# Vision-transformer layer: scores from one stacked matmul, regrouped between SBUF partitions, and f16 parts taken after the regrouping

**Trace summary.** One profiled execution on the slowest core, in us unless ns is written; L12 is line 12 of the kernel. 1 busy time (PEld: TensorE's weight loads), 2 busy tenths in 40 slices (PEclk: granted clock), 3 DMA queues, 4 the chain that ended last, 5 costly groups with the idle time before them and its releaser, 6 DMA issues. The chain is left out here.

```text
span 4580.7 us, 161481 instructions
## 1 busy us (share of the span) xinstructions
PE 4205.8 (92%) x63217; PEld 2676.4 (58%) x63217; DVE 3482.5 (76%) x7338; ACT 3173.0 (69%) x5128; POOL 2954.2 (64%) x1966
## 2 busy tenths in 40 slices
PE   7860799999999999999999999999999999959997
PEld 4540466666666665666566656666666666636665
DVE  6668688878878887888788878887888788736664
ACT  1210688777778787888788877877788778736663
POOL 1125577777777776777677767777777777725555
PEclk9985899999999999999999999999999999969998
DMA  3440200110011001010100010001000100038874
GB/s 112 122 125 9 62 21 21 30 33 22 23 30 31 21 21 40 22 24 21 40 21 21 23 40 22 23 21 40 21 21 22 42 22 21 22 102 195 195 186 108
DMA packets 397500, 228.39 MB, mean 50 GB/s; under 512 B 251671, under 2 KB 365256, under 8 KB 396120
## 3 DMA queue, kind: packets, MB, share of 16 engines
q1 hardware_dynamic: 362776, 188.16, 15.7%
q0 software_dynamic: 28608, 33.86, 3.8%
q10 hardware_dynamic: 6016, 5.08, 0.4%
HBM read 125.95 MB, written 96.28 MB: 49 GB/s over the span
## 5 line engine op out<-in xcount | busy, mean ns | idle before, releaser
L957 POOL TENSOR_TENSOR p_s_l<-p_dd,p_s_h 128x1024 f16<-128x1024 f32 x512 | 1101.0, 2150 | 772.8 <-DVE p_s_h L1175 771.4
L1084 ACT ACTIVATE p_p<-p_ps_a,p_st 128x512 f32<-128x512 f32 x1024 | 705.2, 689 | 695.1 <-DVE p_st L1184 655.2
L959 POOL TENSOR_TENSOR p_s_l<-p_gg,p_s_h 128x1024 f16<-128x1024 f32 x512 | 1100.7, 2150 | 43.2 <-ACT p_gg L1051 40.0
L1399 PE MATMUL p_ps_d<-p_keys,p_q_bd 128*32 128x512 f16 x12288 | 787.9, 391 | 25.4 <-DMA p_keys<-parts_d 24.4
L1179 DVE TENSOR_REDUCE p_mx<-p_ps_a 128x1 f32<-128x512 f32 x1024 | 698.9, 683 | 121.7 <-PE p_ps_a L1420 115.7
L1399 PE MATMUL p_ps_g<-p_keys,p_q_bd 128*32 128x512 f16 x12288 | 759.8, 382 | 0.0
L1227 DVE COPY p_pt<-p_ps_t 128x1024 f32<-128x1024 f32 x512 | 622.2, 1215 | 39.1 <-PE p_ps_t L1442 39.1
L1168 DVE TENSOR_TENSOR p_s_l<-p_ps_d,p_s_h 128x1024 f16<-128x1024 f32 x512 | 622.1, 1215 | 14.8 <-ACT p_s_h L1041 14.5
L1420 PE MATMUL p_ps_a<-p_s_h,p_mix_h 64*64 64x512 f16 x6144 | 609.3, 385 | 13.3 <-issue 12.9
L1420 PE MATMUL p_ps_a<-p_s_h,p_mix_l 64*64 64x512 f16 x6144 | 598.1, 376 | 0.0
L1399 PEld LDWEIGHTS p_ps_g<-p_keys,p_q_bd 128*32 128x32 f16 x12288 | 452.0, 137 | 220.0 <-issue 9.7
(11 more groups left out here) (218 smaller groups left out, 5707.8 us busy)
## 6 DMA issues: line engine op xcount, KB each, us to landing
p_wt<-weights_d SPq DMA_DIRECT2D x78, 512.0 KB, 4.0
p_rows<-sorted_d SPq DMA_DIRECT2D x39, 520.0 KB, 6.5
p_q_bd<-parts_d SPq DMA_DIRECT2D x512, 32.0 KB, 2.2
all_h<-p_hc SPq DMA_DIRECT2D x64, 128.0 KB, 2.1
v_d<-p_vs SPq DMA_DIRECT2D x64, 128.0 KB, 2.0
parts_d<-p_qt_hi SPq DMA_DIRECT2D x32, 256.0 KB, 3.2
parts_d<-p_qt_lo SPq DMA_DIRECT2D x32, 256.0 KB, 3.6
p_piece<-in_w SPq DMA_DIRECT2D x64, 128.0 KB, 2.3
```

The source lines that it names most:

```text
L957: nc.gpsimd.tensor_tensor(s_l[:, k, 1], dd[:], s_h[:, k, 1], ALU.subtract).then_inc(rl_done.sem, 1)
L959: nc.gpsimd.tensor_tensor(s_l[:, k, 2], gg[:], s_h[:, k, 2], ALU.subtract).then_inc(gl_done.sem, 1)
L1084: nc.scalar.activation(p[:, g % 2, x], ps_a[:, x], ACT.Exp, scale=1 / MX, bias=st[:, 0, g, x:x + 1], accum_out=st[:, 1, g, x:x + 1]).then_ ...
L1399: last_mm = pe.matmul(ps[c * 32:(c + 1) * 32, mh], q_bd[:, g // 4, kind * 4 + qp * 2 + hq].rearrange("p h m -> p (h m)")[:, 2 * (g % 4) + ...
```

**Old kernel.**

| | before |
| --- | --- |
| time, median of three | 4580.22 us |
| the profiled execution's own time | 4582.62 us |
| its span | 4580.7 us |
| busy over the span: PE, DVE, ACT, POOL | 92%, 76%, 69%, 64% |
| DVE, low part of the dots from PSUM (L1168), mean of one | 1215 ns |
| DVE, high part of the squares from SBUF (L1175), mean of one | 696 ns |
| ACT, square or copy of a step's scores from PSUM (L1037, L1041, L1047, L1051), mean of one | 1011 to 1048 ns |

**Reference program.**

```python
qkv = (x @ w_qkv.T + b_qkv).reshape(b, n, 3, h, hd).transpose(2, 0, 3, 1, 4)
q, k, v = (qkv[0], qkv[1], qkv[2])
qgr, _ = jnp.linalg.qr(q)
kgr, _ = jnp.linalg.qr(k)
attn_grass = jnp.einsum('bhnd,bhmd->bhnm', qgr, kgr) ** 2 * grassman_scale
dots = jnp.einsum('bhnd,bhmd->bhnm', q, k)
attn_eucl = dots * scale
attn_riem = dots ** 2 * riem_scale
a = jnp.concatenate([attn_eucl, attn_riem, attn_grass], axis=1)   # 24 maps
a = batch_norm(a)                                                 # per map, with given statistics
a = jnp.einsum('oc,bcnm->bonm', conv_w, a) + conv_b[None, :, None, None]
a = jax.nn.softmax(a, axis=-1)
out = jnp.einsum('bhnm,bhmd->bhnd', a, v)
out = out.transpose(0, 2, 1, 3).reshape(b, n, c)
return out @ w_proj.T + b_proj
```

**Modification.** Queries and keys are stacked on 96 partitions as high, low, high against high, high, low, so that one matmul gives the sum of the three part products. The scores come out with the head on the partitions; 8 transfers per step move them within SBUF to the layout in which heads of a query lie together. The dots are copied and the second squares taken on the way out of PSUM; after the regrouping the dots and second squares are split into f16 parts, and the squares of the dots are taken in fp32 and mixed with fp32 weights. Orthonormal queries are made in the attention stage, two groups of 24 small matmuls per block, instead of passing through DRAM. Scores run five steps ahead through one shared PSUM tile, the mixed maps have two buffers, and the residual rows are kept in DRAM.

```diff
-                    for mh in range(2):
-                        for n, (qp, kp) in enumerate(((0, 0), (0, 1), (1, 0))):
-                            for x in range(2):
-                                for hq in range(2):
-                                    c = x * 2 + hq
-                                    last_mm = pe.matmul(ps[c * 32:(c + 1) * 32, mh],
-                                                        q_bd[:, g // 4, kind * 4 + qp * 2 + hq].rearrange("p h m -> p (h m)")[:, 2 * (g % 4) + x::8],
-                                                        keys[:, hq, kp, mh * 512:(mh + 1) * 512], start=(n == 0), stop=(n == 2))
...
+                for mh in range(2):
+                    for i in range(4):
+                        last_mm = pe.matmul(ps_s[i * HD:(i + 1) * HD, mh], q_s[:, g // 4, kind, g % 2 * 4 + i, g // 2 % 2 * HD:(g // 2 % 2 + 1) * HD],
+                                            keys[:, g % 2 * 4 + i, mh * 512:(mh + 1) * 512], start=True, stop=True)
...
-                for n, (kind, w, f) in enumerate(((0, mix_h, s_h), (0, mix_l, s_h), (1, mix_h, s_h), (1, mix_l, s_h), (2, mix_h, s_h),
-                                                  (2, mix_l, s_h), (0, mix_h, s_l), (1, mix_h, s_l), (2, mix_h, s_l))):
...
+                for n, (w, f) in enumerate(((mix_h[:, 0], high[:, 0]), (mix_l[:, 0], high[:, 0]), (mix_h[:, 2], high[:, 1]), (mix_l[:, 2], high[:, 1]),
+                                            (mixer[:, 1].rearrange("p o n -> p (o n)"), dd[:, k]), (mix_h[:, 0], low[:, 0]), (mix_h[:, 2], low[:, 1]))):
...
+            def gather(blk, g, free):
+
+                t, pb, slot = g % 4, g // 2 % 2, g % 2
+                if not slot:
+                    sp.wait_ge(d_out.sem, d_out.done(blk * NG + g + 1))
+                    sp.sem_inc(pass_s, 1)
+                    sp.wait_ge(g_out.sem, g_out.done(blk * NG + g + 1))
+                    sp.sem_inc(pass_s, 1)
+                if free:
+                    sp.wait_ge(mix_mm.sem, mix_mm.done(blk * NG + g - 4))
+                    sp.sem_inc(pass_s, 1)
+                for i in range(4):
+                    for hq in range(2):
+                        sp.dma_start(by_query[hq * 4 + i::H, t], by_head[i * HD + slot:(i + 1) * HD:2, pb, hq]).then_inc(turned_in[t].sem, 16)
...
+                for kind in range(2):
+                    nc.gpsimd.tensor_tensor(f_l[:, k, kind], by_query[:, t, kind], f_h[:, k, kind], ALU.subtract).then_inc(fl_done.sem, 1)
...
+                nc.scalar.copy(by_head[:, pb, hq, 0], ps_s[:]).then_inc(d_out.sem, 1)
...
+                nc.scalar.activation(by_head[:, pb, hq, 1], ps_s[:], ACT.Square, scale=GX).then_inc(g_out.sem, 1)
...
+                nc.scalar.activation(dd[:, k], by_query[:, t, 0], ACT.Square).then_inc(dd_done.sem, 1)
...
+                for kind in range(2):
+                    nc.vector.tensor_copy(f_h[:, k, kind], by_query[:, t, kind]).then_inc(fh_done.sem, 1)
```

More of the change, by code:

```diff
@@ L421, in orthonormal_operands @@
         LAG = 2
-        PAIRS = [slice(2, 6), slice(6, 10), slice(10, 14), slice(14, 16)]
+        PAIRS = [slice(n * 4, n * 4 + 4) for n in range(4)]
         g = m.sb("g", [P, HD, HD])
@@ L455, in orthonormal_operands @@
         stored = m.count("stored", 16)
-        q_in = m.count("q_in", 16 * 4)
-        inv_in = [m.count(f"inv_in{n}", 16 * 4) for n in range(2)]
+        inv_in = m.count("inv_in", 16 * 4)
         pair_mm = m.count("pair_mm")
@@ L479, in _ @@
             sp.wait_ge(stored.sem, 16)
[L480 to L489, removed]
+            for h in range(4):
+                sp.dma_start(rte[h * HD:(h + 1) * HD, :, h * HD:(h + 1) * HD], dr["inv"][h]).then_inc(inv_in.sem, 16)
+            sp.wait_ge(pair_lo.sem, pair_lo.done(3))
+            for j, part in enumerate((0, 0, 1)):
+                for i in range(4):
+                    sp.dma_start(pm_all[j * HD:(j + 1) * HD, 0:B * CK, i], parts[i * HD:(i + 1) * HD, :, part, i * HD:(i + 1) * HD]
+                                 ).then_inc(stores.sem, 16)
             sp.wait_ge(stores.sem, stores.done(0))
@@ L635, in pair, with attention @@
                 last.then_inc(pair_mm.sem, 1)
[L637 to L649, removed]
+            pe.wait_ge(inv_in.sem, inv_in.done(0))
             for n, pairs in enumerate(PAIRS):
-                pe.wait_ge(lo_o.sem, lo_o.done(n))
-                pair(n + 1, pairs)
-def attention(nc, a, dr, hs, late, out):
+                pair(n, pairs)
+def attention(nc, a, dr, pm_all, late, out):
     with ExitStack() as ctx:
@@ L758, in attention @@
         pj_mm = m.count("pj_mm")
-        dh_done = m.count("dh_done")
+        d_out = m.count("d_out")
+        g_out = m.count("g_out")
+        turned_in = [m.count(f"turned_in{t}", 16 * H) for t in range(4)]
         dd_done = m.count("dd_done")
[L761 to L765, removed]
+        fh_done = m.count("fh_done", 2)
+        fl_done = m.count("fl_done", 2)
+        h_in = m.count("h_in", 16)
         mix_gate = m.ctx.enter_context(nc.semaphore("p3_mix_gate"))
@@ L835, in keys_of @@
-            def keys_of(b):
[L836 to L856, removed]
@@ L858, in new_of @@
-            def new_of(b, nb, blk):
-                col = sp.snap(nb * P) if not isinstance(nb, int) else nb * P
-                sp.wait_ge(new_lo.sem, new_lo.done(blk))
-                sp.sem_inc(pass_s, 1)
-                for pr in range(2):
-                    for part in range(2):
-                        sp.dma_start(dr["q_new"][ds(b, 1), pr, :, part, :, ds(col, P)], q_new[pr * 64:(pr + 1) * 64, part]
-                                     ).then_inc(new_out.sem, 16)
+                for j, part in enumerate((0, 1, 0)):
+                    sp.dma_start(q_s[j * HD:(j + 1) * HD, hf, 0], dr["queries"][ds(b, 1), part, :, :, ds(col, 64)]).then_inc(q_in[hf].sem, 16)
@@ L867, in piece_of @@
+            def keys_of(b):
+                for j, part in enumerate((0, 0, 1)):
+                    sp.dma_start(keys[j * HD:(j + 1) * HD], dr["keys"][ds(b, 1), part]).then_inc(k_in.sem, 16)
             def piece_of(b, r):
                 sp.dma_start(piece[:], a["w12"][ds(b, 1), ds(r, 1)].rearrange("e r p n -> (e r p) n")).then_inc(piece_in.sem, 16)
-            def behind(b, r, blk):
-                sp.wait_ge(h_done.sem, h_done.done(blk))
-                sp.sem_inc(pass_s, 1)
-                sp.dma_start(out[blk if isinstance(blk, int) else ds(blk, 1)], hs[:, ds(blk, 1), :]).then_inc(out_set.sem, 16)
-                sp.wait_ge(piece_lo.sem, piece_lo.done(blk))
-                sp.sem_inc(pass_s, 1)
-                sp.dma_start(dr["weight_pieces"][ds(b, 1), ds(r, 1)], parts[:]).then_inc(piece_out.sem, 16)
@@ new lines, in work @@
+            def work(b, nb, blk, follow, first=False, enter=False, last=False):
+                if isinstance(blk, int):
+                    blk0, blk1 = blk - 1, blk + 1
+                else:
+                    blk0, blk1 = sp.snap(blk - 1), sp.snap(blk + 1)
+                for g in range(NG):
+                    if g == 0 and not last:
+                        sp.wait_ge(g_mm.sem, g_mm.done(blk * NG + 3))
+                        sp.sem_inc(pass_s, 1)
+                        queries(*follow, 0)
+                    if g == 2 and not last:
+                        sp.wait_ge(g_mm.sem, g_mm.done(blk * NG + 7))
+                        sp.sem_inc(pass_s, 1)
+                        if isinstance(follow[1], int) and follow[1] == 0:
+                            keys_of(follow[0])
+                        queries(*follow, 1)
+                    if not (last and g >= 4):
+                        gather(*((blk, g + 4) if g < 4 else (blk1, g - 4)), True)
+                    if g == 1:
+                        piece_of(b, nb)
+                    if g == 2 and enter:
+                        sp.wait_ge(pv_mm.sem, pv_mm.done(blk - 1))
+                        sp.sem_inc(pass_s, 1)
+                        sp.dma_start(v[:], dr["v"][ds(b, 1)]).then_inc(v_in.sem, 16)
+                    if g == 4 and not first:
+                        sp.wait_ge(h_done.sem, h_done.done(blk - 1))
+                        sp.sem_inc(pass_s, 1)
+                        sp.dma_start(rows_of(blk0), hx[:]).then_inc(out_set.sem, 16)
+                        h_of(blk)
+                    if g == 7:
+                        sp.wait_ge(piece_lo.sem, piece_lo.done(blk))
+                        sp.sem_inc(pass_s, 1)
+                        sp.dma_start(dr["weight_pieces"][ds(b, 1), ds(nb, 1)], parts[:]).then_inc(piece_out.sem, 16)
@@ new lines, in rows_of, with image @@
+            def rows_of(blk):
+                return out[ds(blk, 1)].rearrange("t p c -> p t c")
+            def image(b, first=False, last=False):
+                work(b, 0, b * NT, (b, 1), first=first, enter=not first)
+                with sp.Fori(1, NT - 1) as nb:
+                    work(b, nb, b * NT + nb, (b, sp.snap(nb + 1)))
```

(159 more changed lines are left out.)

292 lines of the change are left out of this document (86 added, 206 removed).

**Estimate beforehand.** The prediction took TensorE to bound attention, with GpSimd and VectorE nearly level after the change: 5.9 us a step, 3020 us for 512 steps, plus 1053 outside, gives about 4075 us, 8 in 10 between 3800 and 4400.

**Outcome.** Faster: a run takes 2.5% less time than it did.

The changed kernel takes 4461.02 us (median of four runs, 4457.69 to 4482.76) against 4580.18 us: a ratio of 0.9749, 95% interval 0.9718 to 0.9780. It is 119 us faster, where 505 us were forecast. The profiled span is 4457.0 us.

The account below looks back on a forecast made before the run.

Parts of the forecast that it names:

- TensorE bounds the kernel before; fewer matmuls for scores and mixing bring it to 5.2 to 6.1 us a step: In attention, TensorE was busy 979 of 1000 us; scores fall from 48 to 16 matmuls, f16 mixing from 36 to 24.
- the scaling from there to 5.2 to 6.1: TensorE's step in attention: the net of the terms was scaled because group sums overcount overlapping matmuls.
- The fp32 product: In the mixing on TensorE: four added fp32 matmuls of 512 columns, 0.46 us, or 1.6 if one costs four f16 matmuls.
- The 16 score matmuls: Attention scores on TensorE: 16 matmuls a step instead of 48, at 64 ns each, taking away 2.05 us.
- Nearly level, so 5.9 us a step: Attention step: TensorE 5.2 to 6.1 us, GpSimd 5.0, VectorE about 5.1; with waits 5.9 instead of 6.89.
- The term for the waits: Attention step: TensorE, GpSimd and VectorE waiting on each other costs something, included in the 5.9 us without its own size.
- About 1053 us lie outside the attention and hardly change: Outside attention, which ran from 484 to 4011 us before: about 1053 us, added to 3020 us of attention.
- The regrouping transfers fit: Attention: 1 MB a step is moved; a 1 MB load landed in 5.0 us, so several under way with four buffers suffice.
- SyncE's issuing of them could make the kernel slower: Attention: at 0.72 us per transfer, issuing makes 7.1 us a step and 4690 us; chance of a slower kernel 0.08.

**Why the prediction was wrong.**

**The main cause.** The forecast was 4075 us, 8 in 10 between 3800 and 4400, and the kernel took 4461.0. The change took TensorE off the limit as forecast, and a chain between VectorE and GpSimd took its place at 51.6 us per block of eight steps, only 3.1 us below the 54.8 us before. In a step VectorE casts two tiles to f16 (1.28 us together), GpSimd subtracts the casts from their sources (4.23 us), and VectorE makes the next casts only after two maxima and a copy, in its program's order. A cast that starts while GpSimd subtracts is held until the subtraction has ended: a pair begun at 2379.24 us lasted 2.66 us, to 2381.90, since GpSimd was at work until 2380.75. So GpSimd, busy 41 of 51.6 us, and the casts, 10 us without the holds, come largely one after the other: in 47.8 us of the block one or the other is under way. VectorE's block divides into 38.8 us of its own work, 7.5 us in which it is held behind GpSimd (1.5 before the change) and 5.3 us of idle time. Read back from its end through the timeline, the chain of one block lies on VectorE and GpSimd except for 1.7 us. Three runs bear this out for the regular block: with half of the regrouping transfers left out it stayed at 51.6 us; with TensorE's fp32 product left out, some 8 us of its work, it did not get shorter (51.6 to 54.0 us); with one of the two casts left out it fell to 49.7, where 46 to 47 had been expected of this cause.

**How far this goes, and what stays open.** The chain is the longest by a small margin only. Leaving out half of GpSimd's subtractions, 17 us of a block, gave 51.2 us, and 48.2 when half of the transfers were left out as well; leaving out the fp32 product on top gave 46.2 to 47.3. What holds the block at 46 to 50 us once one of these is left out was not settled: TensorE is busy 81 to 90%, VectorE 77 to 85%. The part of the mutual exclusion alone, apart from VectorE's order, was not isolated either: a form of cast that GpSimd never held took 1.21 us instead of 0.68 and made the kernel 2.1% slower than the one before the change, with VectorE's small operations still held 5.7 us of a block.

**TensorE bounds the kernel before; fewer matmuls for scores and mixing bring it to 5.2 to 6.1 us a step: right, in part by luck.** It is 45.85 us in a block of eight, 5.7 us a step and 1.0 less than before. But the terms of that sum, taken from the 6.75 us of TensorE a step before, come to 4.3 to 5.4 us; the scaling from there to 5.2 to 6.1 was not worked out. The fp32 product was given 0.46 to 1.6 us; it takes 1.04 us a step (78.2 us over 600 records, eight records a step). The 16 score matmuls cost 79 ns each (96.5 us over 1216) instead of 64.

**"Nearly level, so 5.9 us a step": the step that failed.** The forecast put TensorE at 5.2 to 6.1 us a step, GpSimd at 5.0 and VectorE at 5.1, and added a little for their waits. The step took 6.45 us. The term for the waits was a guess laid on top of the largest busy time, as if TensorE, GpSimd and VectorE ran beside each other, and no time was set down for one being held by the other. Here two of them run in turn: GpSimd's 4.23 us and 1.28 us of casts are 5.5 us before anything else, and every small operation of the routing and the softmax sums that lies between adds to it. VectorE was busy 5.8 us a step (46.3 in a block) instead of 5.1 (which was worked out from 5.6 before, where the row gives 5.5), and 0.9 of that it was held; GpSimd's 5.1 us were right. Over 512 steps the 0.55 us are 282 us of the 386 that the forecast was off. A row that warned was there: in the kernel before, VectorE's one cast per step was what GpSimd waited for, 109 us in 500, though that cast was hardly ever held itself (696 ns on average).

**"About 1053 us lie outside the attention and hardly change": nearly right; the changes of image inside it had no term.** From the first score matmul to the last the changed kernel takes 3382 us, so 1075 lie outside, 22 more than forecast:

```profile
L1377 PE MATMUL p_ps_s<-p_keys,p_q_s x8192: 376/379/635, 511.8 to 3893.9; 96*32 96x512 f16 x200
```

The first maximum of the attention comes 44 us later than before: 18 of them have passed when the inverses are stored, ahead of the attention, 10 more at the first score matmul, and 16 go into the longer way from there, on which the scores of five steps are made ahead. The end is 22 us shorter. What was left out lies inside. The single buffer of keys on 96 partitions is loaded in three transfers of 512 KB once the last scores of an image are through; they land 7.6 us after their issue, and TensorE stands still for it:

```profile
2203.99 1.04 PE L1377 MATMUL p_ps_s<-p_keys,p_q_s 96*32 96x512 f16 x8 [7.84 <-DMA p_keys<-parts_d]
```

At seven changes of image TensorE waits 55.8 us for keys instead of 24.4 before, and a change costs 12.1 us on average, 85 us in all, on top of the regular blocks; the forecast of 5.9 us a step had no term for it.

**"The regrouping transfers fit": right; "SyncE's issuing of them could make the kernel slower": did not happen.** Issuing costs 0.64 us a transfer instead of the 0.72 feared, 41 us of a block of 51.6. With half of the transfers gone the regular block was no shorter, so this limit lay below the other one, but close enough that it hid 3.0 us a block when half of GpSimd's subtractions were left out alone.

The Trainium skill's page "SBUF — State Buffer", section "Who interferes with whom", says that a VectorE cast in a two-port mode and a GpSimd operation take a shared port pair as an exclusive lock, and that a reduction on VectorE never does. The trace agrees: casts, 684 ns in the median, took up to 2070 beside subtractions of 2134, and the same work as a reduction never took over 1222.

**What to carry to other kernels.**

Before forecasting a gain for taking work off the fullest engine, add up what the next two engines do in turn and not beside each other; a short VectorE cast next to long GpSimd operations counted here with them nearly as one resource, and showed in the groups as small operations with means of almost two microseconds. When several engines come out nearly level (TensorE, VectorE and GpSimd were busy 86, 87 and 77% here), the gain can end at a hand-over between two of them, and taking a single limit away brings little: here 17 us of GpSimd's work out of a block were worth 0.4 us alone, 3.4 with the transfers. And a load moved from one in-order engine to another can cost more than it frees, as it did when one of the casts was given to ScalarE (4546.7 us instead of 4461.0).

**What the hardware showed that was not expected.**

- A VectorE cast of two elements took 1.96 us while a GpSimd subtraction was under way, and 156 ns at its shortest; a cast of 1024 elements a partition took 2070 ns at most and 684 in the median.
- 1 MB a step moved between SBUF partitions, 182 GB/s all through the attention with a DMA share of 0.80, held back the engines in a regular block by nothing that could be measured: 51.6 us with and without half of it.
- An fp32 product of four 64x64 tiles with 512 columns took 1.04 us of TensorE's time, while its f16 counterpart of four matmuls took about 0.22 us in the timeline (starts at 2379.18, 2379.42, 2379.64).
